# Row gathers issued without a bounds check in a graph network kernel

### Which function is being tuned?

```python
def _egnn_conv(x, src, dst, edge_attr, W_msg, W_edge, W_root, b):
    msg = x[src] @ W_msg + edge_attr @ W_edge
    agg = jax.ops.segment_max(msg, dst, num_segments=x.shape[0])
    agg = jnp.where(jnp.isneginf(agg), 0.0, agg)
    return agg + x @ W_root + b
...
c1 = leaky_relu(_egnn_conv(X, src, dst, edge_attr, W1_msg, W1_edge, W1_root, b1))
c2 = leaky_relu(_egnn_conv(c1, src, dst, edge_attr, W2_msg, W2_edge, W2_root, b2))
...
x = _layernorm(x + c2, axis=-1)
```

### What does the change do?

All gathers lose their `bounds_check` and `oob_is_err` arguments. The indices, the tables, the tiles and the waits stay as they are. All gather indices lie inside their tables. The scatters keep the check.

```diff
-            def gather(to, rows, idx, bound, done):
+            def gather(to, rows, idx, done):
                 pool.indirect_dma_start(
-                    out=to, out_offset=None, in_=rows, in_offset=bass.IndirectOffsetOnAxis(ap=idx, axis=0),
-                    bounds_check=bound, oob_is_err=False).then_inc(done, 16)
+                    out=to, out_offset=None, in_=rows, in_offset=bass.IndirectOffsetOnAxis(ap=idx, axis=0))\
+                    .then_inc(done, 16)
...
-                        gather(XG[:, s % NXG, t % Q, :], xrows, srci[:, t:t + 1], NP - 1, xg_in[s % NXG])
+                        gather(XG[:, s % NXG, t % Q, :], xrows, srci[:, t:t + 1], xg_in[s % NXG])
...
-                        gather(YE[:, t, :], xrows, dsti[:, t:t + 1], NP - 1, xd_in[d % 2])
+                        gather(YE[:, t, :], xrows, dsti[:, t:t + 1], xd_in[d % 2])
...
-                    gather(XG[:, m % NXG, t % Q, :], table1, aggi[:, t:t + 1], EP + NZ - 1, xg_in[m % NXG])
+                    gather(XG[:, m % NXG, t % Q, :], table1, aggi[:, t:t + 1], xg_in[m % NXG])
```

### What did one profiled run look like?

The page is one execution under the profiler, slowest core; times in us unless marked ns, Lnnn a source line. Parts: engine busy times, 40 slices in busy tenths (PEclk is TensorE's granted clock), DMA queues, the critical chain, the costliest instruction groups (busy, mean ns, idle before and its releaser), DMA issues.

```text
span 1106.3 us, 23753 instructions
## 1 busy us (share of the span) xinstructions
PE 970.9 (88%) x5883; PEld 710.6 (64%) x5883; DVE 967.8 (87%) x3762; ACT 805.5 (73%) x2163; POOL 810.2 (73%) x792
## 2 busy tenths in 40 slices
PE   1999999898889989889899999999979999999970
PEld 0566665565556556555666677666668888888860
DVE  5899999888898898879799999999989889998870
ACT  1899998887878888779688888888854455555541
POOL 6777777777777777777657777777725777777775
PEclk9999999999999999989999999999979999999995
DMA  5688888777787787767567777666776667766730
GB/s 152 169 245 242 246 241 234 204 225 216 205 232 202 221 225 217 220 185 209 141 206 212 208 209 211 211 205 215 227 230 174 179 194 199 196 211 190 197 113 25
DMA packets 117977, 222.40 MB, mean 201 GB/s; under 512 B 25968, under 2 KB 46390, under 8 KB 117842
## 3 DMA queue, kind: packets, MB, share of 16 engines
q1 hardware_dynamic: 92754, 184.17, 54.4%
q0 software_dynamic: 25088, 36.72, 14.4%
HBM read 135.65 MB, written 87.00 MB: 201 GB/s over the span
## 4 chain that ended last, share of the span: by engine, by line
POOL 31%; issue 27%; DVE 15%; DMA 11%; PE 10%; ACT 3%; POOLq 1%; SPq 0%; DVEq 0%; ACTq 0%
POOL YE L416 13%; POOL XG L416 10%; POOL out_rows L454 8%; DMA YE<-in_xrows,dsti 6%; DVE ST L862 4%; DVE Y L854 2%; DVE C L845 2%; DMA out_rows<-OUTR,outi 2%; DVE MV L870 2%; PE p_row L504 2%; ACT YN L690 2%; PE p_c L502 1%; PE p_c L501 1%; PE p_src L476 1%; PE p_h L476 1%
## 5 line engine op out<-in xcount | busy, mean ns | idle before, releaser
L690 ACT ACTIVATE YN<-Y,NM,RS 128x96 f32<-128x96 f32 x735 | 283.3, 461 | 12.3 <-DVE NM L879 12.2
L454 POOL DMA_INDIRECT out_rows<-OUTR,outi x196 | 199.8, 1020 | 87.1 <-issue 57.3
L416 POOL DMA_INDIRECT XG<-table,aggi x196 | 203.6, 1039 | 77.3 <-issue 69.4
L416 POOL DMA_INDIRECT YE<-in_xrows,dsti x196 | 204.7, 1044 | 59.7 <-issue 58.8
L416 POOL DMA_INDIRECT XG<-in_xrows,srci x196 | 201.0, 1025 | 62.4 <-issue 55.8
L476 PE MATMUL p_h<-XT,wr 128*96 128x512 f32 x294 | 151.1, 596 | 0.0
L862 DVE BATCH_NORM_STATS2 ST<-Y 128x6 f32<-128x96 f32 x784 | 143.9, 245 | 6.8
L914 DVE TENSOR_TENSOR_SCAN SC<-RUN,SC,p_msg 96x512 f32<-96x512 f32 x96 | 121.3, 1264 | 0.0
L845 DVE TENSOR_TENSOR C<-p_c,C 128x384 f32<-128x384 f32 x147 | 79.8, 543 | 31.4 <-ACT C L669 31.1
L504 PE MATMUL p_c<-wr,H 128*128 128x96 f32 x784 | 106.3, 280 | 0.3 <-DVE H L837 0.3
L837 DVE SCALAR_TENSOR_TENSOR H<-H 96x512 f32<-96x512 f32 x147 | 98.7, 671 | 4.5 <-ACT H L663 4.5
(11 more groups left out here) (131 smaller groups left out, 2412.7 us busy)
## 6 DMA issues: line engine op xcount, KB each, us to landing
XT<-in_xcols SPq DMA_DIRECT2D x98, 384.0 KB
out_rows<-YN SPq DMA_DIRECT2D x98, 384.0 KB
RUN<-same_run SPq DMA_DIRECT2D x98, 192.0 KB
SB<-in_src_flat SPq DMA_DIRECT2D x49, 256.0 KB, 4.5
root_src<-RT SPq DMA_DIRECT2D x49, 192.0 KB
table<-ROW SPq DMA_DIRECT2D x49, 192.0 KB, 3.9
z_dst<-HD SPq DMA_DIRECT2D x49, 192.0 KB, 3.9
agg_src<-XG SPq DMA_DIRECT2D x49, 192.0 KB, 4.1
```

The costliest lines, as they stand in the source:

```text
L416: pool.indirect_dma_start(out=to, out_offset=None, in_=rows, in_offset=bass.IndirectOffsetOnAxis(ap=idx, axis=0), bounds_check=bound, oob_ ...
L454: pool.indirect_dma_start(out=out, out_offset=bass.IndirectOffsetOnAxis(ap=outi[:, t:t + 1], axis=0), in_=OUTR[:, g % NOUT, t % Q, :], in_ ...
L690: last = act.activation(YN[:, c % NYN, r, :], Y[:, c % NY, r, :], ACT.Identity, bias=NM[:, c % NLN, r:r + 1], scale=RS[:, c % NLN, r:r + 1])
```

### What were the times without the change?

| | before |
|---|---|
| time, median of 3 runs | 1103.7 us (1103.65 to 1107.97) |
| profiled execution, its own time | 1108.13 us |
| span of its profile | 1106.3 us |
| PE / DVE / ACT / POOL busy | 970.9 / 967.8 / 805.5 / 810.2 us |
| mean granted TensorE clock | 0.964 |
| largest shares of the chain that ended last | POOL 31%, issue 27%, DVE 15%, DMA 11%, PE 10% |

### What was predicted before the run?

GpSimd's x gathers were taken to bound the kernel to about 528 us; 0.055 us saved per gather, 22 us in all, takes 1103 us to 1082 us, 8 times in 10 between 1063 and 1105 us.

### What happened to the run time?

Run time went down by 0.97%.

The changed kernel takes 1092.0 us (1090.5 to 1093.4, four runs) against 1103.7 us (1100.7 to 1108.0, four runs): a ratio of 0.9903, with a 95% interval of 0.988 to 0.9925. It is faster by about 1%, half of what was forecast, and the range of 1063 to 1105 us holds it.

The account below looks back on a forecast made before the run.

Parts of the forecast that it names:

- what bounds the stretch: Up to about 528 us: GpSimd's 392 gathers of x rows, 527.8 us busy and idle together, set the pace.
- nothing from the gathers of the sums: Second stretch: these gathers run beside dense work, TensorE and VectorE at 0.93 and 0.94; faster ones are worth next to nothing.
- The cost of the check: Each x gather: not readable from a row; likeliest saving 0.055 us, in descriptor work or the 0.30 us gap.
- 392 x 0.055 = 22 us as the sum, passed on whole: First stretch: 0.055 us saved on each of 392 x gathers shortens the kernel by the full 22 us.
- The cap: First stretch: VectorE's 0.90 share allows about 475 us, with its waits about 495 us; at most some 33 us gained.

### Why was the prediction right about the pace and twice too large?

**The main cause.** For the first half of the kernel GpSimd issues the gathers of x rows back to back and the other engines wait for them. Without its bounds check a typical gather takes 0.944 us where it took 0.997 us, and the whole kernel moves forward by what these 392 gathers save together. With the check taken from them alone the kernel took 1093.9 us (0.993 of the time before), and with it taken from the 196 gathers of the sums alone 1103.4 us (1.0013), against 1102.5 us for the kernel before beside both; the whole change gives a ratio of 0.9903.

**Right: what bounds the stretch.** The forecast read from 527.8 us of unbroken gather work that GpSimd sets the pace to about 528 us. After the change that work took 513.1 us, again unbroken, and the last x gather started 14.6 us earlier. Behind it the span went on for 577.6 us before and 574.6 us after.

**Right: nothing from the gathers of the sums.** They run beside dense work that fills TensorE and VectorE. With their check gone alone, they were busy for 15.1 us less and idle for 16.0 us more, and the kernel's ratio was 1.0013 (0.9995 to 1.0031).

**The cost of the check, right by a guess.** The forecast took 0.055 us as likeliest; measured is 0.053 us for a typical gather, all in the busy part, and the 0.30 us gap between two gathers stayed. No row of the kernel before had this cost and nothing was worked out for it, so that it came out so close is luck.

**Wrong: 392 x 0.055 = 22 us as the sum, passed on whole.** This step took the saving of a typical gather for the saving of the mean, and only the mean sets the pace. The mean gather became shorter by 13.9 / 392 = 0.035 us. The profile had the hint: a mean of 1,044 ns for a gather that takes 997 ns in the median. The time above 392 median gathers was 14.9 us before and 21.8 us after. Of the 20.8 us that the missing check gives, 6.9 us went back in the profiled runs. The kernel's median gained 11.6 us, half of the 22 us that were forecast.

**What took it back.** VectorE's in-place leaky step reads the same SBUF tile as both of its inputs for 0.68 us. A gather that has the step running 0.1 us after its own start ends 0.81 to 0.88 us behind the step's end, as if it stood still until then. More gathers met it after the change: 73 of 392 had the step running at that moment where 54 had it before, and all but 4 of them in either kernel were longer than the median by over 0.05 us.

With the step made by an instruction of equal length with one input, the extra gather time fell to 1.2 us and the unchecked kernel took 1071.3 us; the kernel with all checks and that same step took 1096.3 us. So removing the check is worth 25.0 us where that step holds no gather, and 11.6 us where it does. With the new values but two inputs again, the kernel took 1094.0 us, and the extra was 23.8 us, so the values are not the reason. Nor is the kind of instruction: another `scalar_tensor_tensor`, 1.14 us long, that reads one tile in SBUF and one in PSUM was running over the same moment of 43 gathers in either kernel, and none of them was long. It is the second input in SBUF that blocks.

The Trainium skill, "SBUF — State Buffer", section "Who interferes with whom", says that a VectorE instruction with two SBUF inputs contends with a GpSimd instruction that reads SBUF, since its second input comes through a read interface that both share. The traces agree with that rule, if the gather counts as such an instruction: its indices are an SBUF tile, though which of its accesses waits, no trace shows. The same section infers that a `tensor_tensor` with both inputs in SBUF doesn't stall DMAs, as writing their descriptors needs the write interface. The leaky step takes its two inputs in the same way, and the indirect gathers here waited for it for up to 0.54 us; for them the measurement decides.

**The cap.** VectorE's work was taken to hold the stretch at about 495 us and the gain at about 33 us. The 495 us don't follow from the rows: 0.90 of 528 us is 475 us, and VectorE's waits of 30.3 us in 400 us, kept over the whole stretch, add 40 us and make it 515 us. The 515 us were no limit. The change ended the gathers' work at 513.1 us while VectorE's wait shrank to 21.7 us in 400 us. The unchecked kernel with the one-input step had its gathers over at 494.5 us, with VectorE busy for 390.6 of 400 us, and took 31.2 us less than the 1102.5 us of the kernel before beside it. That comes near the forecast's 495 us and 33 us, but doesn't show that VectorE is the limit there: GpSimd was still without a wait for data, and no run tried shorter gathers.

**What stays open.** Why more gathers meet the step after the change is not shown. Shorter gathers alone don't do it: with the one-input step, which left nearly all of them as they were, 51 gathers met it with checks and 53 without. With two inputs and no check on the x gathers it was 73, 78 and 83 in three kernels, with the check 54 and 57 in two. How far the typical run of the kernel before is held isn't known either, as its profiled run was its longest. And the 25.0 us are more than the two traces account for, 20.8 us by the shorter gather and 2.1 us by less extra (3.3 to 1.2 us). Runs of the checked kernel with the one-input step lie between 1093.1 and 1099.7 us, and its profiled run was the shortest; those two profiled runs differ by 21.8 us.

### What carries over to other kernels?

When an engine issues one kind of instruction back to back, read the minimum, median and maximum beside the mean: a mean above the median can be time that another engine takes from it, and it changes with every shift between the two. Where gathers issued by GpSimd set the pace, look for VectorE instructions with two inputs in SBUF beside them. Here one such step in a one-input form (without its slope, so not a replacement as it stands) was worth 20.7 us on the unchecked kernel, where dropping the check had given 11.6 us; on the kernel with checks it was worth 6.2 us. The two changes together gave 31.2 us, more than the 17.8 us of each alone added up. A bounds check on a gather whose indices are valid by construction costs 0.053 us for 128 rows, and it is worth removing only where GpSimd is what the others wait for.

### What did the runs show of the hardware?

The check on 128 indices costs 53 ns of a 997 ns gather, and nothing of the 0.30 us between two gathers. A 96x512 scalar_tensor_tensor with both inputs in SBUF (0.68 us) holds back a gather that starts inside it, but for its last tenth of a microsecond: gathers that began 0.11 us or less before its end took no longer than usual. The hold was longest, 0.54 us, for a gather that began 0.02 us into the step. A tensor_scalar with an accumulator output, equally long and with one input, left 48 of 51 gathers that met it alone with checks and 51 of 53 without, and the others were at most 0.11 us longer. A 128x512 tensor_scalar from int32 to bf16 (0.48 us) held gathers too, by up to 0.25 us, although it reads one tile.

The blocking may also be what spreads the runs: the kernel before ranged over 8.7 us in 19 runs, and the unchecked kernel without the two-input step over 0.65 us in four. With checks and the one-input step nine runs still spread over 6.5 us, so blocking by that step alone doesn't explain it.
